# Low parts of the weights by adding DMAs, shorter norm chains and new orders in a two-layer convolution kernel on eight cores

## The chip, the cores and the metric

The kernel runs on all eight cores of one Trainium2 chip. The batch of 128 samples is split, so that each core takes 16 of them and the cores don't talk to each other. The metric is device time in microseconds (us) of the slowest core; lower is better.

## The reference

The input x has shape (128, 1024, 14, 14), float32. There are two layers; `_gn` is a group norm over 32 groups of 32 channels.

```python
# layer 0, on f = _gn(x) as (B, K=1024, S=196)
sq = sum(f * f, axis=1); G = einsum('bks,bkt->bst', f, f)
d2 = maximum(sq[:, :, None] + sq[:, None, :] - 2 * G, 0)
D_ = sqrt(d2) * gauss_dist;  D = D_ / sum(D_, axis=1).reshape(B, S, 1)
M = 1 / S;  up to 10 times: newM = D @ M, stop when mean |newM - M| < 1e-4
x = x + M.reshape(B, 1, 14, 14) * f
# layer 1, on f = _gn(x): each convolution is followed by (y + 1)**2 and a batch norm
h = bn1((conv1x1(f, w1) + 1)**2)      # 1024 -> 256
h = bn2((conv3x3(h, w2) + 1)**2)      # 256 -> 256
h = bn3((conv1x1(h, w3) + 1)**2)      # 256 -> 1024
x = x + h + f
```

## The kernel before

A core works on its 16 samples in eight pairs, and two pairs make a quad. Four slots of `x_ring` hold pairs of x. For precision each operand of a matrix product is split: the high part is the value rounded to a 32-bit format that TensorE reads (`float32r`), the low part is the value less the high part, and a product is high by high, low by high and high by low. ScalarE writes the high parts by a copy that rounds (`f_hi_of`, `w1_hi_of`, `w2_hi_of`, `w3_hi_of`), VectorE the low parts of activations (`f_lo_of`, `points_lo_of`, `h2_lo_of`), GpSimd those of the weights (`w1_lo_of`, `w2_lo_of`, `w3_lo_of`, all through `lows` at L374).

The 3x3 convolution runs on pairs of rows with four points along y (`POINTS`), so that its weights are four sets per half `k` of the input channels: the outer rows g0 and g2 themselves, and the sum and difference of g0 + g2 and g1, which GpSimd forms (`w2_sums_of`). The raw weights wait in slots 2 and 3 of `x_ring`, in `z` and in `h1`, so that later samples are loaded only when they have been split.

Layer 0 of a sample is a chain over all engines: statistics of x (`stat_pieces`, `moments_of`), group sum on TensorE (`sum_group`), variance and scale (`group_var`, `root_var`, `scale_of`), centring in place (`center`), f as high and low part, the gram matrix (`gram`, `corner`), its diagonal (`diag_of`), a copy of high by low (`copy_hl`), rows added (`add_rows`), distances and their roots (`half_distances`, `root_d`), damping by the Gaussian (`damp`), row sums and M (`sum_rows`, `new_m`, `spread_m`, `gain_of`), the product x1 (`x1_of`) and its square (`square_of_x1`) for the second norm. Layer 1 is `conv1`, `square1`, `points_of_rows`, `conv2`, `halves`, `rows_of`, `square2`, `conv3`, `square3`, `add_last`; `u_of` on GpSimd prepares what the last addition adds to.

The order of the work is written out by hand for each engine: a list of calls for the start (layer 0 of samples 0 to 3 and the weights), and `step(q)` for each quad, in which layer 1 of quad q is interleaved with layer 0 of the next four samples. An engine works through its list in order and waits on semaphores between the engines. SyncE issues all DMAs, in one list too.

## Time and profile before

| | |
|---|---|
| median of 3 runs | 390.77 us (389.49 to 390.84) |
| the profiled execution | 389.33 us |
| its span on the slowest core (core 4) | 387.6 us |
| TensorE, VectorE, ScalarE, GpSimd busy | 327.1, 304.3, 243.3, 182.7 us |
| DMA | 30.78 MB, 79 GB/s over the span |

The span goes from the first to the last instruction of a core; the time of an execution has a little more around it. A row of the profile names the line, the engine (PE is TensorE, PEld its weight load, DVE is VectorE, ACT ScalarE, POOL GpSimd, SP SyncE), the operation, what it writes and reads, and a count. "Idle before" is how long the engine had nothing to do ahead of it, and the releaser is what ended that. Operations on GpSimd are timed roughly. PEclk is the granted TensorE clock as a share of the full 2.4 GHz. Busy time counts no waits.

### The profile page before, as it was taken

How to read it: one execution, taken by the hardware profiler on the slowest of the kernel's cores; microseconds unless marked ns; L12 is line 12 of the kernel's file. 1: busy time of each engine (PE TensorE's matmuls, PEld its weight loads, DVE VectorE, ACT ScalarE, POOL GpSimd, SP SyncE). 2: the span in 40 equal slices, each digit the busy share in tenths (PEclk: the TensorE clock that was granted, in tenths of full speed). 3: DMA queues.
4: the chain of work that ended last, by engine and by line, in shares of the span. 5: the costliest groups of instructions: out<-in, count | busy, mean ns of one | idle time of the engine just before them, and what ended most of it. 6: DMA issues, size and time to landing. Idle time of an engine off the chain costs nothing.

```text
span 387.6 us, 5532 instructions; the slowest of 8 cores (384.6 to 387.6 us)
## 1 busy us (share of the span) xinstructions
PE 327.1 (84%) x1904; PEld 320.8 (83%) x1904; DVE 304.3 (79%) x717; ACT 243.3 (63%) x388; POOL 182.7 (47%) x195
## 2 busy tenths in 40 slices
PE   0183573199999999999999899999998999999895
PEld 0182563199999889999999799999997999899895
DVE  2888667787997999997978999989889998453263
ACT  1445546655949886568578966657598675534452
POOL 0076986028993059975000299780002797910000
PEclk9996565578999999889999999989999998999998
DMA  7950004031300002574000023940000044000035
GB/s 178 329 206 1 0 2 167 0 108 42 127 2 0 0 2 86 166 258 158 0 3 0 2 83 106 308 168 2 0 2 0 4 170 163 0 2 0 0 136 197
DMA packets 8811, 30.78 MB, mean 79 GB/s; under 512 B 848, under 2 KB 2256, under 8 KB 8400
## 3 DMA queue, kind: packets, MB, share of 16 engines
q1 hardware_dynamic: 8784, 30.44, 22.6%
q8 instruction: 15, 0.25, 0.3%
q14 instruction: 12, 0.10, 0.1%
HBM read 17.59 MB, written 12.85 MB: 79 GB/s over the span
## 4 chain that ended last, share of the span: by engine, by line
PE 76%; DVE 11%; ACT 7%; issue 2%; DMA 2%; SPq 1%; ACTq 0%; DVEq 0%
PE conv_ps L1182 26%; PE conv_ps L1200 16%; PE conv_ps L1159 10%; PE gram_ps L1086 7%; PE conv_ps L1164 5%; PE corner_ps L1093 4%; PE gram_ps L1100 3%; ACT f_room L435 3%; DVE f_room L791 3%; DMA x_ring<-x 2%; PE gram_ps L1102 2%; DVE x_ring L742 1%; ACT h L477 1%; DVE f_room L864 1%; ACT h L483 1%
## 5 line engine op out<-in xcount | busy, mean ns | idle before, releaser
L343 POOL TENSOR_SCALAR x_ring<-x_ring,u_scale,u_shift 128x196 f32<-128x196 f32 x128 | 123.7, 981 | 15.7 <-DVE f_room L791 15.5
L1182 PE MATMUL conv_ps<-f_room,w 128*128 128x364 f32 (+1 forms) x576 | 104.7, 336 | 2.2 <-DVE f_room L864 2.2
L1182 PEld LDWEIGHTS conv_ps<-f_room,w 128*128 128x128 f32 x576 | 97.9, 188 | 2.7 <-issue 2.7
L1200 PE MATMUL conv_ps<-h_parts,w 128*128 128x392 f32 x384 | 74.3, 347 | 1.4 <-DVE h_parts L889 1.4
L1200 PEld LDWEIGHTS conv_ps<-h_parts,w 128*128 128x128 f32 x384 | 68.6, 191 | 1.8 <-DVE h_parts L889 1.8
L791 DVE SCALAR_TENSOR_TENSOR f_room<-x_ring,scale,f_room 128x1568 fp32r<-128x1568 f32 (+1 forms) x36 | 60.2, 1692 | 5.4 <-ACT f_room L435 5.0
L435 ACT ACTIVATE f_room<-x_ring,scale 128x1568 fp32r<-128x1568 f32 (+1 forms) x36 | 51.2, 1453 | 13.2 <-DVE scale L777 8.2
L330 POOL TENSOR_TENSOR u_scale<-scale,ones 128x2 f32<-128x2 f32 x8 | 9.8, 1231 | 93.7 <-DVE scale L777 93.6
L1159 PE MATMUL conv_ps<-f_room,w 128*128 128x392 f32 x256 | 54.0, 369 | 0.0
L1159 PEld LDWEIGHTS conv_ps<-f_room,w 128*128 128x128 f32 x256 | 51.0, 212 | 0.0
L1086 PE MATMUL gram_ps<-f_room 128*128 128x392 f32 x128 | 30.8, 390 | 18.5 <-DVE f_room L791 18.0
L896 DVE SCALAR_TENSOR_TENSOR x_ring<-z,bn_scale,x_ring 128x392 f32<-128x392 f32 x64 | 38.2, 633 | 7.9 <-ACT z L525 7.9
L1086 PEld LDWEIGHTS gram_ps<-f_room 128*128 128x128 f32 x128 | 26.3, 220 | 20.7 <-issue 20.0
L525 ACT ACTIVATE z<-conv_ps 128x392 f32<-128x392 f32 x64 | 30.4, 492 | 15.2 <-PE conv_ps L1200 15.0
L721 DVE BATCH_NORM_STATS2 pieces<-x_ring 128x6 f32<-128x392 f32 x64 | 31.6, 554 | 8.1 <-DMA x_ring<-x 8.0
L742 DVE CUSTOM_DVE_ANT_1 x_ring<-x_ring,gain 128x1568 f32<-128x1568 f32 x16 | 29.2, 1823 | 4.7 <-ACT gain L467 4.6
L374 POOL TENSOR_TENSOR w<-x_ring,w 128x384 fp32r<-128x384 f32 (+1 forms) x16 | 21.4, 1364 | 20.0 <-ACT w L533 12.3
L459 ACT ACTIVATE f_room<-x_ring 128x1568 fp32r<-128x1568 f32 x16 | 24.2, 1514 | 4.6 <-DVE moments L742 4.4
L1164 PE MATMUL conv_ps<-f_room,w 128*128 128x392 f32 x128 | 27.0, 356 | 0.0
L1164 PEld LDWEIGHTS conv_ps<-f_room,w 128*128 128x128 f32 x128 | 24.5, 203 | 0.0
L424 ACT ACTIVATE x_ring<-x_ring,neg_mean 128x1568 f32<-128x1568 f32 x15 | 23.9, 1591 | 0.0
L374 POOL TENSOR_TENSOR w<-z,w 128x384 fp32r<-128x384 f32 (+1 forms) x7 | 10.6, 1541 | 27.2 <-ACT w L633 21.0
(118 smaller groups left out, 471.3 us busy)
## 6 DMA issues: line engine op xcount, KB each, us to landing
x_ring<-x SPq DMA_DIRECT2D x14, 784.0 KB, 7.4
out<-x_ring SPq DMA_DIRECT2D x14, 784.0 KB, 3.9
x_ring<-weights SPq DMA_DIRECT2D x2, 1152.0 KB, 18.3
x_ring<-x SPq DMA_DIRECT2D x4, 392.0 KB, 6.8
out<-x_ring SPq DMA_DIRECT2D x4, 392.0 KB, 2.5
x_ring<-weights SPq DMA_DIRECT2D x1, 1024.0 KB, 5.8
z<-weights SPq DMA_DIRECT2D x1, 768.0 KB, 8.6
h<-weights SPq DMA_DIRECT2D x1, 256.0 KB, 10.7
```

The costliest lines, as they stand in the source:

```text
L343: last = nc.gpsimd.tensor_scalar(at[:, j], at[:, j], u_scale[:, n % 2:n % 2 + 1], u_shift[:, n % 2, j:j + 1], ALU.mult, ALU.add)
L374: last = nc.gpsimd.tensor_tensor(low[:, at], whole[:, at], high[:, at].bitcast(F32), ALU.subtract)
L435: nc.scalar.activation(f_of(n, 0)[:, js], x_ring[:, n // 2 % SLOTS, n % 2, js], ACT.Identity, scale=scale[norm][:, n // 2 % SLOTS, n % 2:n ...
L721: last = nc.vector.bn_stats(pieces[:, s, a, :], row[:, a])
L742: nc.vector.tensor_tensor_reduce(out=at, in0=at, in1=gain[:, s].unsqueeze(1).to_broadcast([P, CJ, S]), scale=1.0, scalar=0.0, op0=ALU.mult ...
L791: nc.vector.scalar_tensor_tensor(f_of(n, 1)[:, js], x_ring[:, slot, s, js], scale[norm][:, slot, s:s + 1], f_of(n, 0)[:, js].bitcast(F32), ...
L896: nc.vector.scalar_tensor_tensor(at, z[:, j % ZB].rearrange("p (s n) -> p s n", s=2), bn_scale[:, BN_LAST + j:BN_LAST + j + 1], at, ALU.mu ...
L1086: nc.tensor.matmul(gram_ps[s][:, 0:2 * S], f[:, c, 0, 0:P], f[:, c].rearrange("p a n -> p (a n)"), start=c == 0, stop=False, skip_group_ch ...
L1159: nc.tensor.matmul(conv_ps[bank][:, 0:2 * S], w1[:, w, j * MID + m * P:j * MID + (m + 1) * P], fb[0][:, :, j], start=(j == 0 and w == 0), ...
L1164: last = nc.tensor.matmul(conv_ps[bank][:, 0:2 * S], w1[:, 0, j * MID + m * P:j * MID + (m + 1) * P], fb[1][:, :, j], start=False, stop=(j ...
L1182: last = nc.tensor.matmul(to, w2[:, w, i, k, dx * MID + m * P:dx * MID + (m + 1) * P], points_of(q, k, f)[:, i, :, GROUP * (left + dx - 1) ...
L1200: last = nc.tensor.matmul(conv_ps[bank][:, 0:2 * S], w3[:, w, (k * CJ + j) * P:(k * CJ + j + 1) * P], h2_parts[:, f, k, 2 * (pair % 2):2 * ...
```

## The change

It has four parts.

1. The low parts of all weights are no longer subtracted on GpSimd. ScalarE writes the rounded weights a second time with the sign turned into the place of the low part (`w1_neg_of`, `w2_neg_of`, `w3_neg_of`), and a DMA issued from GpSimd adds the whole weights to it (`accum_op=ALU.add`); those of w1, w3 and the outer rows are read from HBM, the sums and differences from SBUF. TensorE waits for the high part and for that DMA.
2. The sums of the 3x3 weights stay on GpSimd, in two functions (`w2_outer_of`, `w2_sums_of`) that stand apart in its list.
3. `group_var` reads its sums from PSUM without a copy, squares the negated mean, and has one step less; `scale_of` has four operations in place of five, `moments_of` two independent ones in place of two that follow each other.
4. All lists are worked out anew: those of the start and those of `step(q)`, on all engines, and what SyncE waits for.

```diff
                 at = W1 + k * W2 // MC
                 sp.dma_start(slots[k][:, 0:W2 // MC], weights[:, at:at + W2 // MC]).then_inc(w2_loaded[k], 16)
-            sp.wait_ge(w2_lo, PT)
+            sp.wait_ge(w2_hi, PT)
+            sp.wait_ge(w2_neg, PT)
+            sp.wait_ge(w2_lo[0][1], 16)
             load(4)
             load(5)
-            sp.wait_ge(w2_lo, 2 * PT)
+            sp.wait_ge(w2_hi, 2 * PT)
+            sp.wait_ge(w2_neg, 2 * PT)
+            sp.wait_ge(w2_lo[1][1], 16)
             sp.dma_start(w3_raw, weights[:, W1 + W2:]).then_inc(w3_loaded, 16)
-            sp.wait_ge(w3_lo, 1)
+            sp.wait_ge(w3_hi, 1)
+            sp.wait_ge(w3_neg, 1)
             load(6)
             load(7)
...
+            def w2_lo_of(i, k):
+                pool.wait_ge(w2_neg, w2_rank(i, k))
+                if POINTS[i] in (1, 2):
+                    whole = point_of_w2(i, k)
+                else:
+                    at = W1 + k * W2 // MC + (0 if POINTS[i] == 0 else 2) * 3 * MID
+                    whole = weights[:, at:at + 3 * MID]
+                nc.gpsimd.dma_start(w2[:, 1, i, k], whole, accum_op=ALU.add).then_inc(w2_lo[k][i], 16)
+
+            def w1_lo_of():
+                pool.wait_ge(w1_neg, 1)
+                nc.gpsimd.dma_start(w1[:, 1], weights[:, 0:W1], accum_op=ALU.add).then_inc(w1_lo, 16)
+
+            def w3_lo_of():
+                pool.wait_ge(w3_neg, 1)
+                nc.gpsimd.dma_start(w3[:, 1], weights[:, W1 + W2:], accum_op=ALU.add).then_inc(w3_lo, 16)
+
+            def w2_outer_of(k):
+
+                pool.wait_ge(w2_loaded[k], 16)
+                for half in range(2):
+                    at = slice(half * 3 * MID // 2, (half + 1) * 3 * MID // 2)
+                    nc.gpsimd.tensor_tensor(w2_ends[k][:, at], w2_raw[k][0][:, at], w2_raw[k][2][:, at], ALU.add
+                                            ).then_inc(w2_sums, 1)
+
             def w2_sums_of(k):
-                pool.wait_ge(w2_loaded[k], 16)
                 if k == 0:
...
-            w1_lo_of()
+            w2_outer_of(0)
             w2_sums_of(0)
-            w2_lo_of(0, 0)
-            w2_lo_of(1, 0)
-            w2_sums_of(1)
             w2_lo_of(2, 0)
             w2_lo_of(3, 0)
+            w2_lo_of(0, 0)
+            w2_outer_of(1)
+            w2_lo_of(1, 0)
+            w2_lo_of(2, 1)
+            w2_lo_of(3, 1)
+            w1_lo_of()
+            w2_sums_of(1)
+            zero_edges()
             w2_lo_of(0, 1)
             w2_lo_of(1, 1)
-            w2_lo_of(2, 1)
-            w2_lo_of(3, 1)
-            zero_edges()
-            w3_lo_of()
             u_terms_of(0)
             u_of(0)
             u_of(1)
+            w3_lo_of()
             u_terms_of(1)
             u_of(2)
...
-            def w2_hi_of(i, k):
-                if i < 2:
+            def w2_whole(i, k):
+                if POINTS[i] in (1, 2):
                     act.wait_ge(w2_sums, 6 * k + 6)
                 else:
                     act.wait_ge(w2_loaded[k], 16)
-                nc.scalar.activation(w2[:, 0, i, k], point_of_w2(i, k), ACT.Copy).then_inc(w2_hi, 1)
+                return point_of_w2(i, k)
+
+            def w2_hi_of(i, k):
+                nc.scalar.activation(w2[:, 0, i, k], w2_whole(i, k), ACT.Copy).then_inc(w2_hi, 1)
+
+            def w2_neg_of(i, k):
+                nc.scalar.activation(w2[:, 1, i, k], w2_whole(i, k), ACT.Copy, scale=-1.0).then_inc(w2_neg, 1)
             def w3_hi_of():
                 act.wait_ge(w3_loaded, 16)
                 nc.scalar.activation(w3[:, 0], w3_raw, ACT.Copy).then_inc(w3_hi, 1)
+
+            def w3_neg_of():
+                act.wait_ge(w3_loaded, 16)
+                nc.scalar.activation(w3[:, 1], w3_raw, ACT.Copy, scale=-1.0).then_inc(w3_neg, 1)
...
                     square1(q, 0, 1)
                 square1(q, 1, 0)
+                if e:
+                    root_var(0, b + 1)
                 points_hi_of(q, 0, 0)
+                if e:
+                    center(0, n)
                 points_hi_of(q, 0, 1)
                 square1(q, 1, 1)
                 if e:
-                    root_var(0, b + 1)
-                    center(0, n)
+                    f_hi_of(0, n)
                 points_hi_of(q, 1, 0)
-                if e:
-                    f_hi_of(0, n)
-                points_hi_of(q, 1, 1)
                 if e:
...
                     last = nc.scalar.activation(w1[:, 0, at], raw, ACT.Copy)
                 last.then_inc(w1_hi, 1)
+            def w1_neg_of():
+                act.wait_ge(w1_loaded, 32)
+                for raw, at in w1_raw:
+                    last = nc.scalar.activation(w1[:, 1, at], raw, ACT.Copy, scale=-1.0)
+                last.then_inc(w1_neg, 1)
+
+            bn_root()
             root_var(0, 0)
             center(0, 0)
             f_hi_of(0, 0, 0)
             f_hi_of(0, 0, 1)
             f_hi_of(0, 1, 0)
+            w1_neg_of()
             f_hi_of(0, 1, 1)
+            copy_hl(0)
             w1_hi_of()
-            copy_hl(0)
             root_d(0)
+            w2_hi_of(2, 0)
+            w2_neg_of(2, 0)
+            w2_neg_of(3, 0)
+            w2_hi_of(3, 0)
+            root_var(0, 1)
+            center(0, 3)
             copy_hl(1)
-            bn_root()
+            f_hi_of(0, 2)
             gain_of(0)
-            root_var(0, 1)
             root_d(1)
-            w2_hi_of(0, 0)
-            center(0, 3)
-            w2_hi_of(1, 0)
-            f_hi_of(0, 2)
-            w2_hi_of(2, 0)
+            w2_neg_of(0, 0)
+            w2_neg_of(1, 0)
             f_hi_of(0, 3)
-            w2_hi_of(3, 0)
+            w2_neg_of(2, 1)
+            gain_of(1)
             copy_hl(2)
             square_of_x1(0)
-            gain_of(1)
+            w2_neg_of(3, 1)
             root_d(2)
+            w2_hi_of(0, 0)
             square_of_x1(1)
-            root_var(1, 0)
-            w2_hi_of(0, 1)
             copy_hl(3)
             center(1, 0)
-            w2_hi_of(1, 1)
-            w2_hi_of(2, 1)
+            root_var(1, 0)
+            gain_of(2)
             root_d(3)
             f_hi_of(1, 0, 0)
-            gain_of(2)
-            square_of_x1(2)
-            gain_of(3)
+            w2_neg_of(0, 1)
             f_hi_of(1, 1, 0)
             f_hi_of(1, 0, 1)
+            gain_of(3)
+            w2_neg_of(1, 1)
             f_hi_of(1, 1, 1)
+            square_of_x1(2)
             square_of_x1(3)
+            w2_hi_of(1, 0)
+            w2_hi_of(2, 1)
+            root_var(1, 1)
             w2_hi_of(3, 1)
-            root_var(1, 1)
+            w2_hi_of(0, 1)
             f_hi_of(1, 2)
+            w2_hi_of(1, 1)
             f_hi_of(1, 3)
+            square1(0, 0, 0)
             w3_hi_of()
-            square1(0, 0, 0)
+            w3_neg_of()
             square1(0, 0, 1)
             for q in range(quads):
...
                 for s in range(2):
                     last = nc.vector.bn_aggr(moments[0][:, s, :], pieces[:, s].rearrange("p a e -> p (a e)"))
                 last.then_inc(moments_chain, 1)
-                dve.wait_ge(moments_chain, 2 * j + 1)
-                nc.vector.tensor_tensor(mean_sq[0][:, :], moments[0][:, :, 0], moments[0][:, :, 0], ALU.mult
-                                        ).then_inc(moments_chain, 1)
-                dve.wait_ge(moments_chain, 2 * j + 2)
-                nc.vector.tensor_tensor(moments[0][:, :, 1], moments[0][:, :, 1], mean_sq[0][:, :], ALU.add
-                                        ).then_inc(moments_done[0], 1)
+                dve.wait_ge(moments_chain, j + 1)
+                for s in range(2):
+                    mean, second = moments[0][:, s, 0:1], moments[0][:, s, 1:2]
+                    last = nc.vector.tensor_scalar(second, mean, mean, second, ALU.mult, ALU.add)
+                last.then_inc(moments_done[0], 1)
             def x1_of(n):
                 s = n % 2
@@ -745,37 +789,32 @@
             def group_var(n, j):
                 dve.wait_ge(group_summed[n], j + 1)
-                nc.vector.tensor_copy(group[n][:, :, :].rearrange("p s e -> p (s e)"), stat_ps[:, 4 * n:4 * n + 4]
-                                      ).then_inc(var_chain[n], 1)
-                dve.wait_ge(var_chain[n], 3 * j + 1)
-
+                sums = stat_ps[:, 4 * n:4 * n + 4].rearrange("p (s e) -> p s e", s=2)
                 share = 1.0 if n == 0 else 1.0 / (CJ * S)
-                nc.vector.tensor_scalar(neg_mean[n][:, j % SLOTS], group[n][:, :, 0], -share, None, ALU.mult
+                nc.vector.tensor_scalar(neg_mean[n][:, j % SLOTS], sums[:, :, 0], -share, None, ALU.mult
                                         ).then_inc(neg_mean_done[n], 1)
-                nc.vector.scalar_tensor_tensor(mean_sq[n][:, :], group[n][:, :, 0], share * share, group[n][:, :, 0],
-                                               ALU.mult, ALU.mult).then_inc(var_chain[n], 1)
-                dve.wait_ge(var_chain[n], 3 * j + 2)
-                nc.vector.tensor_tensor(var[n][:, :], group[n][:, :, 1], mean_sq[n][:, :], ALU.subtract
+                dve.wait_ge(neg_mean_done[n], j + 1)
+                nc.vector.tensor_tensor(mean_sq[n][:, :], neg_mean[n][:, j % SLOTS], neg_mean[n][:, j % SLOTS],
+                                        ALU.mult).then_inc(var_chain[n], 1)
+                dve.wait_ge(var_chain[n], 2 * j + 1)
+                nc.vector.tensor_tensor(var[n][:, :], sums[:, :, 1], mean_sq[n][:, :], ALU.subtract
                                         ).then_inc(var_chain[n], 1)
-                dve.wait_ge(var_chain[n], 3 * j + 3)
+                dve.wait_ge(var_chain[n], 2 * j + 2)
                 nc.vector.tensor_scalar(var[n][:, :], var[n][:, :], 0.0, GN_EPS, ALU.max, ALU.add
                                         ).then_inc(var_done[n], 1)
             def scale_of(n, j):
                 dve.wait_ge(std_done[n], j + 1)
                 nc.vector.reciprocal(rec[n][:, :], std[n][:, :]).then_inc(scale_chain[n], 1)
-                dve.wait_ge(scale_chain[n], 4 * j + 1)
+                dve.wait_ge(scale_chain[n], 3 * j + 1)
                 nc.vector.tensor_tensor(mean_sq[n][:, :], var[n][:, :], rec[n][:, :], ALU.mult
                                         ).then_inc(scale_chain[n], 1)
-                dve.wait_ge(scale_chain[n], 4 * j + 2)
-                nc.vector.tensor_tensor(mean_sq[n][:, :], mean_sq[n][:, :], rec[n][:, :], ALU.mult
-                                        ).then_inc(scale_chain[n], 1)
-                dve.wait_ge(scale_chain[n], 4 * j + 3)
-                nc.vector.tensor_scalar(mean_sq[n][:, :], mean_sq[n][:, :], -0.5, 1.5, ALU.mult, ALU.add
-                                        ).then_inc(scale_chain[n], 1)
-                dve.wait_ge(scale_chain[n], 4 * j + 4)
-                nc.vector.tensor_tensor(scale[n][:, j % SLOTS], mean_sq[n][:, :], rec[n][:, :], ALU.mult
-                                        ).then_inc(scale_done[n], 1)
+                dve.wait_ge(scale_chain[n], 3 * j + 2)
+                nc.vector.scalar_tensor_tensor(mean_sq[n][:, :], mean_sq[n][:, :], -0.5, rec[n][:, :], ALU.mult,
+                                               ALU.mult).then_inc(scale_chain[n], 1)
+                dve.wait_ge(scale_chain[n], 3 * j + 3)
+                nc.vector.scalar_tensor_tensor(scale[n][:, j % SLOTS], mean_sq[n][:, :], 1.5, rec[n][:, :], ALU.add,
+                                               ALU.mult).then_inc(scale_done[n], 1)
             def center(norm, n):
...
                 points_lo_of(q, 0, 0)
                 if e:
-                    group_var(0, b + 1)
+                    scale_of(0, b + 1)
                 points_lo_of(q, 0, 1)
+                if e:
+                    stat_pieces(n + 2, range(0, 2))
                 points_of_rows(q, 1, 0)
                 if e:
-                    scale_of(0, b + 1)
+                    f_lo_of(0, n)
                 points_lo_of(q, 1, 0)
+                if e:
+                    stat_pieces(n + 2, range(2, 4))
                 points_of_rows(q, 1, 1)
                 if e:
-                    f_lo_of(0, n)
-                    stat_pieces(n + 2, range(0, 2))
-                points_lo_of(q, 1, 1)
-                if e:
-                    stat_pieces(n + 2, range(2, 4))
                     f_lo_of(0, n + 1)
-                halves(q, 0)
-                if e:
...
             f_lo_of(0, 1, 0)
-            f_lo_of(0, 1, 1)
             stat_pieces(2, range(0, 2))
             stat_pieces(2, range(2, 4))
             diag_of(0)
             stat_pieces(3, range(0, 2))
+            f_lo_of(0, 1, 1)
+            half_distances(0)
             stat_pieces(3, range(2, 4))
             moments_of(1)
-            half_distances(0)
+            damp(0)
             diag_of(1)
-            damp(0)
+            group_var(0, 1)
+            scale_of(0, 1)
+            center(0, 2)
             new_m(0)
-            group_var(0, 1)
             half_distances(1)
-            scale_of(0, 1)
+            f_lo_of(0, 2)
             damp(1)
-            center(0, 2)
             x1_of(0)
-            f_lo_of(0, 2)
+            new_m(1)
+            diag_of(2)
             f_lo_of(0, 3)
-            diag_of(2)
-            new_m(1)
             half_distances(2)
             x1_of(1)
-            batchnorm()
-            group_var(1, 0)
             damp(2)
             diag_of(3)
-            center(1, 1)
+            new_m(2)
+            group_var(1, 0)
             half_distances(3)
             scale_of(1, 0)
+            center(1, 1)
             damp(3)
-            new_m(2)
-            x1_of(2)
             f_lo_of(1, 0, 0)
             new_m(3)
+            x1_of(2)
             x1_of(3)
             f_lo_of(1, 1, 0)
             f_lo_of(1, 0, 1)
             f_lo_of(1, 1, 1)
             group_var(1, 1)
+            center(1, 2)
             scale_of(1, 1)
-            center(1, 2)
+            batchnorm()
             center(1, 3)
             f_lo_of(1, 2)
...
@@ -1257,32 +1302,34 @@
                 conv3(a, 3, [0])
                 if e:
                     gram(n + 2)
+                conv3(a, 0, [1])
+                if e:
                     corner(n + 2)
+                conv3(a, 1, [1])
+                if e:
                     gram(n + 3)
-                conv3(a, 0, [1])
-                if e:
...
@@ -1291,25 +1338,25 @@
             sum_group(0, 0)
             gram(0)
             corner(0)
+            add_rows(0)
             gram(1)
             corner(1)
-            add_rows(0)
             sum_group(0, 1)
             sum_rows(0)
             add_rows(1)
             spread_m(0)
             gram(2)
+            sum_rows(1)
             corner(2)
-            sum_rows(1)
+            spread_m(1)
             add_rows(2)
-            spread_m(1)
             gram(3)
-            sum_group(1, 0)
             corner(3)
             sum_rows(2)
+            sum_group(1, 0)
+            spread_m(2)
```

What the cut leaves out is more of the same kind: calls within `step(q)` of VectorE, ScalarE and TensorE that change places, and the semaphores.

## Rows read from the trace of the kernel before

**Rows 1.** The page's first line: the span and the cores.
```profile
span 387.6 us, 5532 instructions; the slowest of 8 cores (384.6 to 387.6 us)
```

**Rows 2.** By stretch, busy us: PE, PEld, DVE, ACT, POOL; granted clock; DMA.
```profile
58.00:78.20 20.20, 5.78 (x28) 5.14 (x28) 14.85 (x36) 13.37 (x22) 6.54 (x6) 0.52 0.22 80
...
99.00:179.60 80.60, 78.46 (x476) 77.16 (x476) 73.01 (x176) 57.86 (x94) 56.97 (x68) 0.96 0.25 86
...
259.60:387.60 128.00, 119.71 (x714) 117.94 (x714) 88.46 (x197) 77.92 (x126) 38.14 (x40) 0.98 0.13 51
```

**Rows 3.** TensorE in order of time: start, us, line, work, idle before and releaser.
```profile
42.44 2.95 PE L1086 MATMUL gram_ps<-f_room 128*128 128x392 f32 x8 [8.30 <-DVE f_room L791]
...
72.00 0.80 PE L1100 MATMUL gram_ps<-eye_once_twice,m 128*128 128x128 f32 x2 [3.80 <-DVE m L837]
...
77.65 0.59 PE L1144 MATMUL stat_ps<-moments,const 128*128 128x4 f32 x2 [4.52 <-ACT f_room L459]
78.09 5.16 PE L1159 MATMUL conv_ps<-f_room,w 128*128 128x392 f32 x16
...
136.52 1.67 PE L1086 MATMUL gram_ps<-f_room 128*128 128x392 f32 x8 [1.62 <-DVE f_room L791]
...
179.63 7.94 PE L1182 MATMUL conv_ps<-f_room,w 128*128 128x392 f32 x45 [0.49 <-DVE f_room L864]
```

**Rows 4.** GpSimd's groups by form, 0 to 93.1 us: count, busy, mean ns, idle.
```profile
L374 POOL TENSOR_TENSOR w<-x_ring,w 128x384 fp32r<-128x384 f32 x12 | 16.3, 1386 | 12.4 <-ACT w L533 12.3
L374 POOL TENSOR_TENSOR w<-z,w 128x384 fp32r<-128x384 f32 x4 | 6.9, 1739 | 6.2 <-ACT w L533 6.2
L374 POOL TENSOR_TENSOR w<-x_ring,w 128x512 fp32r<-128x512 f32 x4 | 5.0, 1295 | 7.5 <-ACT w L537 7.5
L369 POOL TENSOR_TENSOR x_ring<-x_ring 128x384 f32<-128x384 f32 x4 | 4.1, 1021 | 0.0
...
L374 POOL TENSOR_TENSOR w<-z,w 128x512 fp32r<-128x512 f32 x3 | 3.8, 1278 | 21.0 <-ACT w L633 21.0
```

**Rows 5.** VectorE in order of time, up to 66 us.
```profile
29.09 1.01 DVE L825 CUSTOM_DVE_ANT_0 d<-d,const 128x196 f32<-128x196 f32 x1 [0.69 <-ACT d L451]
...
40.13 4.67 DVE L791 SCALAR_TENSOR_TENSOR f_room<-x_ring,scale,f_room 128x1568 fp32r<-128x1568 f32 x2 [1.29 <-ACT f_room L435]
...
53.94 0.22 DVE L695 RECIPROCAL bn_std<-bn_std 128x12 f32<-128x12 f32 x1
...
57.47 0.17 DVE L710 TENSOR_TENSOR bn_shift<-bn_in,bn_shift 128x12 f32<-128x12 f32 x1
...
58.28 0.36 DVE L825 CUSTOM_DVE_ANT_0 d<-d,const 128x196 f32<-128x196 f32 x1
...
63.27 0.92 DVE L771 TENSOR_TENSOR mean_sq<-mean_sq,rec_std 128x2 f32<-128x2 f32 x1
```

**Rows 6.** VectorE's groups by form, 99 to 387 us.
```profile
L791 DVE SCALAR_TENSOR_TENSOR f_room<-x_ring,scale,f_room 128x1568 fp32r<-128x1568 f32 x24 | 44.1, 1848 | 2.8 <-ACT f_room L435 2.5
...
L742 DVE CUSTOM_DVE_ANT_1 x_ring<-x_ring,gain 128x1568 f32<-128x1568 f32 x12 | 21.6, 1798 | 0.7 <-ACT gain L467 0.7
...
L771 DVE TENSOR_TENSOR mean_sq<-mean_sq,rec_std 128x2 f32<-128x2 f32 x12 | 2.0, 168 | 0.4
```

**Rows 7.** ScalarE's groups by form, 0 to 93.1 us.
```profile
L435 ACT ACTIVATE f_room<-x_ring,scale 128x1568 fp32r<-128x1568 f32 x4 | 6.3, 1595 | 2.0 <-DVE x_ring L784 2.0
...
L533 ACT ACTIVATE w<-x_ring 128x768 fp32r<-128x768 f32 x6 | 4.9, 828 | 0.0
...
L537 ACT ACTIVATE w<-x_ring 128x2048 fp32r<-128x2048 f32 x1 | 1.9, 1923 | 0.2 <-DMA x_ring<-weights 0.2
...
L633 ACT ACTIVATE w<-z 128x1536 fp32r<-128x1536 f32 x1 | 1.5, 1470 | 0.0
```

**Rows 8.** DMA issues: the weights' loads; minimum, median and maximum to landing at L286.
```profile
x_ring<-weights SPq DMA_DIRECT2D x1, 1024.0 KB, 5.8
...
DMA to landing us min/median/max: 17.0/18.3/19.6
```

185 lines of the change are left out of this document (91 added, 94 removed).

## The prediction

> **What bounds the kernel now.** I first looked at the spans [rows 1]: the cores lie within 3 us of each other, so one core stands for all. Then at busy time by stage [rows 2]. From 99 us on TensorE is busy for 78.46 of 80.60 us of one step over four samples and 119.71 of 128.00 us at the end: the loop is bound by TensorE, and what is idle in it is small. Before that it is not: between 58.0 and 78.2 us TensorE works 5.78 of 20.20 us. Third, TensorE's order of time [rows 3]: the first gram of samples 2 and 3 begins at 42.44 after 8.30 us of idleness, the spread of sample 3 comes at 72.00 after 3.80, and the last group sum at 77.65 after 4.52; right behind it, at 78.09, the first convolution starts. In the loop only 1.62 us ahead of a gram and 0.49 us ahead of the first 3x3 product are lost in each step. So the change can pay only ahead of 78.1 us. The share of busy time (PE 84%) hides this, as it is a mean of two stages.
>
> What makes the start long is read on VectorE and GpSimd. While GpSimd subtracts [rows 4], operations of VectorE that read two operands from SBUF last longer: a product over 2 columns takes 0.92 us at 63.27, its mean later in the run is 0.168 [rows 5, 6]; the damping of 196 columns takes 1.01 at 29.09 and 0.36 at 58.28; two low parts of f take 4.67 us where later ones have a mean of 1.85 each. They wait for one whole GpSimd instruction, about 1 us. Eight batch-norm operations, the first at 53.94 and the last at 57.47, stand in the middle of this and cost 3.7 us.
>
> **What the change removes.** GpSimd loses 24 subtractions: 16 of 384 columns for w2 (16.3 + 6.9 us [rows 4]), 8 of 512 for w1 and w3 (two groups of 5.0 and 3.8 us, and one more of 1.3): 33.3 us. What stays is 12 sums of about 1.02 us, 12 us in all. By order of the waits they fall at about 25 to 31, 38 to 41 and 50 to 55 us. VectorE loses a copy and a step of the scale chain in each norm (0.2 us each with its handover), one step in the moments.
>
> **What it adds.** ScalarE writes the negated rounded weights: 1.47 us for three quarters of w1 and so 2.0 for all of it, 8 x 0.83 for w2, 1.92 for w3 [rows 7], 10.6 us in all, of which some 8.7 ahead of the first convolution. Before, ScalarE was busy 13.37 of the 20.20 us up to 78.2 [rows 2]. GpSimd now issues ten adding DMAs, for which the trace has no row. Bounds: a plain load of 1024 KB lands in 5.8 us [rows 8]; the pair of 1152 KB in 17.0 and 19.6 us from issue, queued behind all loads of x. Adding needs more, so 5.8 us per MB is the lower end and 19.6 the upper one. I take that even the upper end is hidden, the cover being the chain from sample 0 to sample 3: w1's is issued at about 47 us and needed at 67. Without that cover each us of it is a us of the end.
>
> **The walk through the start**, with TensorE at its low clock (granted 0.52 in 58 to 78 [rows 2]: time divided between 1.2 and 2.4 GHz), durations as in the rows and handovers of 0.1 us.
> - To sample 0's distances. Two steps less in the first chains bring f 0.3 us forward. The negated w1 (2.0 us) stands ahead of the last quarter of f on ScalarE, so the gram of sample 1 comes later; but the rows of sample 0 are added ahead of it (at 25.1 us), and its sum goes out at 30.2, about 1 us earlier than now.
> - To the gram of sample 2. The variance of pair 1 is now ahead of the new m of sample 0: started at 30.6, scale ready at 32.45, centred at 33.4. ScalarE's high part [1.6 us, rows 7] follows at 33.6 instead of behind two roundings of w2. The low part on VectorE waits for the distances of sample 1 (35.35 to 35.95), takes 1.85 and ends at 37.8. Gram at 37.95 instead of 42.44 [rows 3]: 4.5 us won.
> - To the spread of sample 3. Gram 2 to 40.9 (2.95 us [rows 3]), corner to 43.0, rows added 44.85 to 46.7 (behind a gain and a copy on ScalarE), gram 3 to 49.65, corner to 51.0, spread of sample 2 to 53.6, rows of sample 3 to 55.5, distances 56.15, roots 57.25, damping to 58.4 behind the scale and the centring, low part of f (0.95) and new m to 59.9, spread at 60.05. That is 22.1 us for 29.56 before: 3.7 for the batch-norm operations, which now run behind the low parts of f, 2.5 for a scale chain whose steps took up to 0.92 us beside GpSimd [rows 5] and take 0.2 alone with their handovers, the rest by order.
> - To the convolution. Products for samples 2 and 3 (1.8 each [rows 6]) to 61.7 and 63.5; ScalarE has a negation (0.83) and a high part of f ahead of the two squares (1.6 each with their sums [rows 7]) and ends at 66.4. Group sum at 66.45, convolution at 67.05. This part is 7.0 us and was 6.1.
>
> Sum: 78.1 - 67.05 = 11.1 us (4.5 at the gram, 7.5 at the spread, 0.8 lost behind it). Two things are taken off. GpSimd's outer and inner sums at 38 to 41 and 50 to 55 can each hold an operation of VectorE for 0.75 us (0.92 - 0.168): I count two, 1.5 us; bounds 0 and 3. And ScalarE has 3.8 us of w3 ahead of the second square of conv 1; the load of w3 is issued when the last rounded w2 exists, about 71.9, and lands 5.8 later, at 77.7 at best, so that these end at 81.5 to 82.7, and the square that opens the 3x3 product comes 0.3 to 1.3 us late: I take 0.7. What remains is 8.9 us.
>
> **The loop.** Each part of a step was moved on all engines. The gram of sample n + 2 still stands behind the same four products of conv 3 and still waits for f, whose room becomes free only with the last 3x3 product; its 1.62 us stay. The 0.49 us ahead of the first 3x3 product stay too, since the square, the four row differences and the low part stand in the same order behind the third conv 1. Centring of f (1.6 us) moved ahead of the second pair of points: these come 1.2 us later and are needed 3.2 us after the first. The last points of a step, behind two low parts of f and a pair of statistics, come at 193.0 in the times of the second step, and TensorE wants them at 193.9: 0.9 us of cover, three times. Without it the step would lose what goes over. I take 0; bounds -1 and +2 over the three steps. The loads of samples 4 and 5 now wait for the fourth rounded point of w2, about 67.1, and land at 75 (1.5 MB at 5.8 us per MB [rows 8]) while their statistics begin at 76: hidden, and 2 us of ScalarE's lateness would uncover it, though TensorE has 15 us of conv 1 in hand. The low part of w3 is issued behind u of samples 0 and 1 (16 operations, some 1 us each), at about 88, and needed only behind all 3x3 products, after 110.
>
> **Against the profile's own time.** Span 387.6 - 8.9 = 378.7; that execution took 389.33 us, 1.7 beside the span, and the median of the runs is 390.77. So 390.77 - 8.9 = 381.9 us.
>
> **A page against it.** VectorE's centrings, 1.0 us for 1568 columns, lie beside the DMAs that GpSimd issues. The Trainium skill (SBUF — State Buffer, "Door 1" box on SWDGE, "Who interferes with whom") says that descriptors of such a DMA can't be written while VectorE is in a two-port mode. By it, each of the seven DMAs ahead of conv 1 waits up to one centring: 7 us over 36, and with the cover above the sum stays; where each costs more it becomes the third rival. No row of before shows such a DMA.
>
> **Rivals.**
> - *The adding DMAs are slow* (0.11, slower than before). Six w2 parts (2.36 MB) from about 31 us and w1's 1.05 MB behind them must land before conv 1. For 67 they have 36 us, 95 GB/s; a plain load moves 1.05 MB in 5.8, 181 GB/s. At a third of that rate (60 GB/s) they end at 31 + 57 = 88, conv 1 starts 9.9 us later than now: 400. It decides at 78.1, that is 72 GB/s over 47 us. For it speaks that three streams touch SBUF or HBM where a load has two; against it, that half the plain rate would still do (31 + 38 = 69: only 2 us of the win). The Trainium skill (Collectives: The Full Stack, "The bandwidth ceiling") says that an adding DMA costs a second read, not the arithmetic, and halves the rate; that is the case of 69, and puts the time at 384.
> - *Half of it comes* (0.22): the locks are not gone, as the sums stay and u of the first samples now runs from 71 on beside the low parts of f, and ScalarE's 8.7 us stretch the chain from 50 to 67. 4 to 5 us are left: 386.3.
> - *GpSimd's queue is late* (0.06): its second sums stand behind seven DMA issues, and ScalarE's negated points wait for them at 58. From 31 it has 27 us for seven issues and 6 us of sums: 3 us each. At 4 it costs 7 us: 389, no change.
> - *The loop gets worse* (0.04): the points come late by 1.5 us in each of three steps, 386.
> - The forecast (0.57): 379 to 384.5.
>
> **Numbers.** 0.5% (2 us, about what a measurement of this kernel tells from no change) is 388.8 to 392.7. Faster: forecast, half and the loop's case, 0.83; same: GpSimd's queue and the near side of slow DMAs, 0.07; slower 0.10. The range reaches from 11.1 + 1 us won (378.5) to the upper end of the half case, 388.5; forecast, half and loop lie in it.
>
> **What would show it.** First conv 1 at 67 to 69 us; gram of sample 2 near 38; products over 2 columns near 0.17 us in 56 to 67; the step still 80 us with a gap of 1.6 at the gram; GpSimd busy some 33 us less, ScalarE 10.6 more. I am wrong if TensorE's first conv 1 waits for a DMA, if ScalarE waits long for GpSimd's second sums, or if steps grow past 81 us.

## The result, and the profile after

The kernel after takes 382.09 us (median of 8 runs, 380.85 to 383.18), the kernel before, run beside it, 390.02. The ratio is 0.979, with a 95% interval of 0.977 to 0.981: 8 us less. The forecast was 381.9. All times and ratios from here on leave out executions in which the cores of one die (four of the eight) ran at a lower clock and took some per cent longer.

In the profiled execution after (382.18 us) the span is 380.4 us; its slowest core is core 6 where it was core 4 before. The rows of TensorE on that core, in order of time, show the start as [rows 3] did (start, us, line, work, idle time before it):

```profile
38.63 2.96 PE L1127 MATMUL gram_ps<-f_room 128*128 128x392 f32 x8 [1.78 <-DVE f_room L830]
...
46.40 1.67 PE L1127 MATMUL gram_ps<-f_room 128*128 128x392 f32 x8
...
53.74 0.38 PE L1166 MATMUL gram_ps<-ones,d 128*68 128x1 f32 x2 [4.72 <-DVE d L866]
...
62.07 0.80 PE L1141 MATMUL gram_ps<-eye_once_twice,m 128*128 128x128 f32 x2 [0.87 <-DVE m L876]
...
68.48 0.59 PE L1185 MATMUL stat_ps<-moments,const 128*128 128x4 f32 x2 [5.29 <-ACT f_room L473]
68.93 5.57 PE L1201 MATMUL conv_ps<-f_room,w 128*128 128x392 f32 x16
...
90.99 6.52 PE L1225 MATMUL conv_ps<-f_room,w 128*128 128x392 f32 x36 [0.63 <-DVE f_room L905]
...
172.02 1.29 PE L1225 MATMUL conv_ps<-f_room,w 128*128 128x392 f32 x6 [0.16 <-DVE f_room L905]
```

The gram of sample 2 starts at 38.63 for 42.44, the first convolution at 68.93 for 78.09, 9.2 us earlier (9.3 as a mean of the eight cores). The first 3x3 product starts at 90.99; before it was 99.06 on its core, so 8.1 us are left of that: the first convolution runs 1.0 us longer, and the gap ahead of the 3x3 product is 0.63 us for 0.50. From there to the end it is 289.4 us, and was 288.5 (289.4 and 289.2 as means of the eight cores).

The stages (columns as in [rows 2]) say the same: the steps are what they were.

```profile
58.00:78.20 20.20, 11.46 (x46) 11.18 (x47) 18.83 (x44) 18.10 (x25) 6.66 (x7) 0.58 0.53 145
...
90.99:172.02 81.03, 78.98 (x476) 77.31 (x477) 72.48 (x168) 57.83 (x94) 47.93 (x51) 0.96 0.32 101
172.02:252.26 80.24, 77.92 (x476) 76.27 (x477) 71.90 (x168) 57.62 (x94) 35.79 (x39) 0.98 0.24 81
```

One wait is new. TensorE stands 4.72 us ahead of the row sums of sample 2, for the damping. On VectorE (start, us, line, work) the last damping product of that sample lasts 4.47 us, where it takes 0.22 for samples 1 and 3 (and 1.03 for sample 0, beside earlier sums); it is so on every core of this execution:

```profile
49.22 4.47 DVE L866 TENSOR_TENSOR d<-d,const 68x68 f32<-68x68 f32 x1
```

GpSimd is at that time in the four inner sums of k = 1, right behind two DMA issues:

```profile
47.98 0.87 POOL L372 DMA_DIRECT2D w<-weights  x1 [3.81 <-ACT w L554]
48.52 1.22 POOL L376 DMA_DIRECT2D w<-weights  x1
49.08 1.69 POOL L398 TENSOR_TENSOR z<-x_ring 128x384 f32<-128x384 f32 x1
50.12 1.59 POOL L400 TENSOR_TENSOR x_ring<-x_ring 128x384 f32<-128x384 f32 x1
51.07 1.58 POOL L398 TENSOR_TENSOR z<-x_ring 128x384 f32<-128x384 f32 x1
52.02 1.57 POOL L400 TENSOR_TENSOR x_ring<-x_ring 128x384 f32<-128x384 f32 x1
```

A record begins 0.95 us after the one before but lasts 1.6. Where nothing stands ahead of them the same sums have records of 1.0 (runs 5 and 12), so I read the other 0.65 us as waiting in line. The product starts with the first sum and ends with the last, at 53.69 and 53.59. The kernel before had no row for adding DMAs; here they are (KB each, median us from issue to landing, of the stretch up to 130 us; the third line is w3's plain load, as in [rows 8]):

```profile
w<-weights POOLq DMA_DIRECT2D x2, 1024.0 KB, 12.5
...
w<-weights POOLq DMA_DIRECT2D x4, 384.0 KB, 6.1
x_ring<-weights SPq DMA_DIRECT2D x1, 1024.0 KB, 6.9
...
w<-z POOLq DMA_DIRECT2D x2, 384.0 KB, 3.9
```

The 12.5 us are the middle of two transfers: w1's took 11.5 us (10.6 to 12.0 on the eight cores), w3's 13.5.

### The profile page after: what moved, and what is told of

Read it like the earlier page. It is cut to its first block, busy times and chain, and to the rows that moved or that the text cites. A ratio compares the mean times of both kernels' runs of the same rounds, so it can differ in the third digit from the quotient of the medians.

```text
span 380.4 us, 5510 instructions; the slowest of 8 cores (378.2 to 380.4 us)
## 1 busy us (share of the span) xinstructions
PE 328.3 (86%) x1904; PEld 320.7 (84%) x1904; DVE 297.2 (78%) x685; ACT 252.1 (66%) x399; POOL 159.3 (42%) x181
## 4 chain that ended last, share of the span: by engine, by line
PE 70%; DVE 14%; ACT 9%; DMA 4%; issue 2%; SPq 1%; ACTq 0%; DVEq 0%
PE conv_ps L1225 27%; PE conv_ps L1244 15%; PE gram_ps L1127 7%; PE conv_ps L1201 6%; PE corner_ps L1134 4%; DVE f_room L830 3%; PE gram_ps L1141 3%; PE conv_ps L1206 3%; ACT f_room L449 2%; DMA x_ring<-x 2%; DMA x_ring<-weights 2%; PE gram_ps L1143 2%; DVE pieces L766 1%; DVE d L866 1%; DVE x_ring L937 1%
## 5 line engine op out<-in xcount | busy, mean ns | idle before, releaser
L1225 PE MATMUL conv_ps<-f_room,w 128*128 128x364 f32 (+1 forms) x576 | 106.2, 339 | 2.0 <-DVE f_room L905 1.9
L1244 PE MATMUL conv_ps<-h_parts,w 128*128 128x392 f32 x384 | 75.1, 346 | 1.4 <-DVE h_parts L930 1.4
L830 DVE SCALAR_TENSOR_TENSOR f_room<-x_ring,scale,f_room 128x1568 fp32r<-128x1568 f32 (+1 forms) x36 | 59.4, 1669 | 5.0 <-ACT f_room L449 5.0
L340 POOL TENSOR_TENSOR u_scale<-scale,ones 128x2 f32<-128x2 f32 x8 | 3.9, 490 | 112.5 <-DVE scale L816 105.1
L937 DVE SCALAR_TENSOR_TENSOR x_ring<-z,bn_scale,x_ring 128x392 f32<-128x392 f32 x64 | 39.0, 647 | 6.7 <-ACT z L540 6.6
L786 DVE CUSTOM_DVE_ANT_1 x_ring<-x_ring,gain 128x1568 f32<-128x1568 f32 x16 | 28.4, 1788 | 1.1 <-ACT gain L481 1.1
L1185 PEld LDWEIGHTS stat_ps<-moments,const 128*128 128x128 f32 x32 | 6.2, 227 | 20.5 <-issue 12.7
L1185 PE MATMUL stat_ps<-moments,const 128*128 128x4 f32 x32 | 6.1, 262 | 18.9 <-DVE moments L778 13.6
## 6 DMA issues: line engine op xcount, KB each, us to landing
w<-weights POOLq DMA_DIRECT2D x2, 1024.0 KB, 12.5
```

The lines of the kernel that those rows point to most:

```text
L786: nc.vector.tensor_tensor_reduce(out=at, in0=at, in1=gain[:, s].unsqueeze(1).to_broadcast([P, CJ, S]), scale=1.0, scalar=0.0, op0=ALU.mult ...
L830: nc.vector.scalar_tensor_tensor(f_of(n, 1)[:, js], x_ring[:, slot, s, js], scale[norm][:, slot, s:s + 1], f_of(n, 0)[:, js].bitcast(F32), ...
L937: nc.vector.scalar_tensor_tensor(at, z[:, j % ZB].rearrange("p (s n) -> p s n", s=2), bn_scale[:, BN_LAST + j:BN_LAST + j + 1], at, ALU.mu ...
L1225: last = nc.tensor.matmul(to, w2[:, w, i, k, dx * MID + m * P:dx * MID + (m + 1) * P], points_of(q, k, f)[:, i, :, GROUP * (left + dx - 1) ...
L1244: last = nc.tensor.matmul(conv_ps[bank][:, 0:2 * S], w3[:, w, (k * CJ + j) * P:(k * CJ + j + 1) * P], h2_parts[:, f, k, 2 * (pair % 2):2 * ...
```

## The experiments

Theory 1 is the one that the prediction opens with: GpSimd's subtractions held VectorE, the adding DMAs took them off, and the win comes from that. (Its sum gives them only 2.5 us by name.) Theory 2: the order of the lists in the start brings the win, whoever makes the low parts. A second question is what the 4.47 us cost.

The runs fell on three chips. On the first (runs 1 to 4) the kernel before took 390.8 us, on the second (runs 5 to 8) 385.75, on the third (runs 9 to 12) 385.9. So ratios, each to the kernel before on its chip, are compared; on the third, the kernel after was run again as the measure.

**1. The sums of k = 1 later**, behind the third damping product.

```diff
             w1_lo_of()
+            pool.wait_ge(damped, 3)
             w2_sums_of(1)
```

> The changed kernel, in which GpSimd's four inner sums of the second half of w2 wait until sample 2 is damped. Theory (the shared port): in the changed kernel the second product of the damping of sample 2 took 4.47 us instead of 0.22, as it was held for all four sums, and this lies on the path to the first convolution. Here the damping takes 0.5 us in all, later VectorE operations are held for at most 1 us each, the first product of conv 1 starts at 65.5 to 67 us instead of 68.9, and the time is 379 to 381 us. Rival (another wait ends just as late, or the sums hold as much where they now stand): conv 1 starts at 68.5 to 69.5, time 381.5 to 383.

378.74 us, ratio 0.969 (0.967 to 0.971) for 0.979: 4 us more won. The product takes 0.22 and the first convolution starts at 64.32, 4.6 us earlier (3.8 as a mean of the eight cores). On the slowest core, core 3, 2.2 us of that go again ahead of the 3x3 product; here TensorE and then ScalarE:

```profile
87.44 7.97 PE L1226 MATMUL conv_ps<-f_room,w 128*128 128x392 f32 x36 [2.85 <-DVE f_room L906]
```
```profile
77.11 1.92 ACT L559 ACTIVATE w<-x_ring 128x2048 fp32r<-128x2048 f32 x1 [4.46 <-DMA x_ring<-weights]
```

Two squares of the first convolution stand behind ScalarE's copies of w3, and these behind the load. On core 3 GpSimd's sums have records of 1.00 us at 0.96, and the one operation of VectorE that they hold, on 2 columns, lasts 1.00 (it reads a single operand, as does the scale step of 0.92 us at 64.23 in the kernel before: two inputs are not needed to be held). On the other seven cores the records are 1.20 to 1.25 us, and the next product over 2 columns, 0.17 us alone, lasts 1.46 to 2.17 us, until the last sum ends. So the hold of a whole run of sums has only moved to an operation that costs less.

**2. The adding DMAs alone**, in the lists of before: ScalarE writes each negated part ahead of the plain one, GpSimd issues an adding DMA where it subtracted.

> The kernel before with its own lists, in which the low parts alone are made in the new way: ScalarE's negated copy stands right beside each rounded copy, GpSimd issues the adding DMA where it subtracted. Theory (the port): some 6 to 8 us by which VectorE's small operations were held in 27 to 67 us go away, ScalarE's 10 us more take back 2 to 4; conv 1 starts at 73 to 75 instead of 78.1, time 386 to 387.5. Rival (the gain is one of order alone, ScalarE's copies cost what the port gives): conv 1 at 77.5 to 80, time 389 to 392.

394.52 us, ratio 1.010 (1.008 to 1.012): slower than before, by more than the rival's 392. The low parts of f of samples 2 and 3 now last longer than in [rows 5], for they are held through all six sums of k = 1 (39.42 to 45.5 us), which follow a DMA issue:

```profile
40.82 8.09 DVE L804 SCALAR_TENSOR_TENSOR f_room<-x_ring,scale,f_room 128x1568 fp32r<-128x1568 f32 x2 [2.75 <-ACT f_room L442]
```

The gram of sample 2 moves from 42.44 to 47.29. Against theory 1: without subtractions the start is no shorter in the old order. It isn't a clean test, since the new hold and ScalarE's extra copies, put where the old ones stood, are both in it.

**3. Batch norm later**: the kernel before, `batchnorm()` moved behind `scale_of(1, 1)`.

> The kernel before with the eight batch-norm operations alone moved behind the second norm of samples 2 and 3. Theory as in the prediction: their 3.7 us are on the path, conv 1 starts at 74.5 to 75.5, time 387. Rival: behind them VectorE would have waited for the corner of sample 3, which ends at 57.1, so that only the time from there to 58.7 is on the path: conv 1 at 76 to 77, time 388.5 to 389.5.

390.31 us, ratio 0.999 (0.997 to 1.000). From the gram of sample 2 to the first convolution it is 34.55 us for 35.65 (1.2 us less as a mean of the eight cores). `group_var` stood behind batch norm; now it waits 2.11 us for its group sum:

```profile
54.23 0.16 DVE L748 COPY group<-stat_ps 128x4 f32<-128x4 f32 x1 [2.11 <-PE stat_ps L1144]
```

So some 1.2 us of the 3.7 lay on the path.

**4. The old steps**: the kernel after with the three `step(q)` of before.

> The changed kernel with the three lists of a step (VectorE, ScalarE, TensorE) of the kernel before; the start is the changed one. From the first 3x3 product to the end the trace before shows 288.5 us and the changed one 289.4. Theory (the new step costs 0.2 to 0.5 us each, as its group sum now waits for the moments between two products of conv 1): here 288.5 again, time 0.5 to 1 us below the changed kernel, 381 to 381.6. Rival (the difference is the core's clock and noise): 289 to 289.8, time 382.

382.87 us, ratio 0.980 (0.978 to 0.982): the new steps bring nothing that can be measured, and cost nothing.

**5. The sums apart**: each inner sum of k = 1 waits until the one before has ended.

```diff
-                    pool.wait_ge(w2_sums, 6 * k + half + 1)
+                    pool.wait_ge(w2_sums, 6 * k + 2 + 2 * half)
                     nc.gpsimd.tensor_tensor(w2_sum[k][:, at], ...)
+                    pool.wait_ge(w2_sums, 6 * k + 3 + 2 * half)
                     nc.gpsimd.tensor_tensor(w2_ends[k][:, at], ...)
```

> The kernel after with one wait added between each two of the four inner row sums of k = 1 on GpSimd, so that each is sent only when the one before it has ended; when the first one starts and what else is computed stay as they are. In the kernel after, the damping product of sample 2 (d<-d,const, 68x68, a VectorE operation with two inputs in SBUF, 0.22 us when nothing is in its way) lasts 4.47 us: from the first of the four sums to the end of the last. Theory A (what holds it is the run of sums that already wait on GpSimd: their records last 1.6 to 1.7 us at a distance of 0.95): with gaps between the sums it is let through after one of them, about 1.0 to 1.3 us, later two-input operations may be held once each, and the kernel is 2 to 4 us faster than the kernel after, about 378 to 380, ratio to before 0.968 to 0.973. Theory B (any four sums one behind the other hold it, queued or not): the 4.47 us stay, the sums take 0.2 to 0.5 us more because of the waits, and the time is 382 to 383 us, ratio 0.978 to 0.981.

378.29 us, ratio 0.980 (0.978 to 0.983). By itself this lies in theory B's range, which was set from the first chip; the kernel after has 0.987 on the third chip, with the same time for before, so that it is some 2.7 us less, though the two were not on one chip. The trace decides by itself. First VectorE, then GpSimd, core 4:

```profile
48.99 1.64 DVE L867 TENSOR_TENSOR d<-d,const 68x68 f32<-68x68 f32 x1
```
```profile
48.85 1.68 POOL L398 TENSOR_TENSOR z<-x_ring 128x384 f32<-128x384 f32 x1
50.62 0.99 POOL L401 TENSOR_TENSOR x_ring<-x_ring 128x384 f32<-128x384 f32 x1
51.69 1.00 POOL L398 TENSOR_TENSOR z<-x_ring 128x384 f32<-128x384 f32 x1
```

The product is held by the first sum alone and ends with it. The sums are the same, at almost the same time; only the line in front of GpSimd is gone. The product takes 1.63 to 1.66 us on all eight cores. Theory A of this run has the mechanism; its 1.0 to 1.3 us for the product were too small, as the first sum itself still stands behind a DMA issue.

**6. The copies of w3 later**, the plain one behind square (0, 0, 1), the negated one behind (0, 1, 0).

```diff
             square1(0, 0, 0)
-            w3_hi_of()
-            w3_neg_of()
             square1(0, 0, 1)
+            w3_hi_of()
...
                 square1(q, 1, 0)
+                if q == 0:
+                    w3_neg_of()
```

> The kernel after with ScalarE's two copies of the last weights moved: the plain one behind the second square of conv1 (0, 0, 1), the negated one behind the first square of the second pair (0, 1, 0), so that no square of conv1 stands behind the wait for their load (2.84 us in the kernel after). Theory A (the wait is almost covered: TensorE stands only 0.63 us ahead of the 3x3 product): 0.3 to 0.8 us faster than the kernel after, about 381.5 us, and the 3x3 product starts with a gap of less than 0.3 us. Theory B (the wait of 2.84 us is all on the path): 2 to 3 us faster, 379 to 380. If the loads of samples 6 and 7, which stand behind both copies, come too late for the statistics in the first step, it is slower than the kernel after.

385.25 us, ratio 0.998 (0.997 to 1.000): the whole win gone. Both theories missed, and the sentence behind them came true. SP's loads of samples 6 and 7 wait for the negated copy (issued at 89.07 for 84.63); VectorE, core 2, then stands at their statistics, and TensorE behind it:

```profile
96.35 1.04 DVE L767 BATCH_NORM_STATS2 pieces<-x_ring 128x6 f32<-128x392 f32 x2 [3.21 <-DMA x_ring<-x]
```
```profile
90.99 6.39 PE L1226 MATMUL conv_ps<-f_room,w 128*128 128x392 f32 x36 [0.95 <-DVE f_room L906]
100.70 2.95 PE L1128 MATMUL gram_ps<-f_room 128*128 128x392 f32 x8 [3.33 <-DVE f_room L831]
```

The cores differ by 12 us (372.5 to 384.3), as the load's time does: the statistics waited 0.37 us on core 4 and 3.35 on core 7.

**7. Both**: 1 and 6 together.

> The kernel after with both: the sums of k = 1 wait for the third damping product, as in the earlier run with the sums later (378.74 us), and ScalarE's copies of the last weights stand behind the squares of conv1. In the earlier run TensorE stood 2.85 us ahead of the 3x3 product, because both squares of the product ahead of it stood behind the load of the last weights. Theory A (the two stalls are in one chain, and the second opened only when the first one went): the gap of 2.85 us goes almost whole, 2.3 to 2.8 us faster than that run, 376 to 376.5 us, ratio to before 0.961 to 0.964. Theory B (behind the copies something else ends the wait, the squares of the second pair or VectorE's points): at most 1 us faster than that run, 377.7 us or more.

380.32 us, ratio 0.986 (0.984 to 0.987). The gap of 2.85 us ahead of the 3x3 product shrinks to 0.96, but the gram behind it stands 3.63 us for the same late load. The ratio fits theory B, but neither theory named this wait.

**8. The short chains alone**, in the kernel before.

> The kernel before with the shorter norm chains alone (moments, group variance read straight from PSUM, scale in four operations for five), all orders and the row sums as before. The walk of the prediction gave the chains a fifth of a microsecond here and there (one operation of 0.16 to 0.22 us less in each scale and each group variance, two of them in line ahead of the spread of sample 3). Theory A (they are small and partly hidden): 0.2 to 1 us faster than before, ratio 0.997 to 1.000. Theory B (in before the scale's operations were held by GpSimd's sums for 0.92 us each, so one held operation fewer counts): 1 to 2 us faster, ratio 0.995 to 0.997.

Ratio 0.999 (0.997 to 1.000): theory A, at its small end. This is in the old order; in the new one the short chains weren't tried apart.

**9. The kernel after again**, on the third chip.

> The changed kernel itself, unaltered, on the same chip as the three beside it, as the measure for them (382.09 us and a ratio of 0.979 to before where it was measured first). Expected of both theories: the ratio again 0.977 to 0.981; where the chip grants its TensorE a higher clock, as the one of the runs e5 to e8 did (0.95 for 0.92), both times are lower and the ratio moves by at most 0.005.

380.59 us, ratio 0.987 (0.985 to 0.990). The expectation missed: from the result above to this chip the kernel before went from 390.0 to 385.9 us, the kernel after only from 382.1 to 380.6. (Run 4, on the first chip, stands at 0.980.) What makes the difference is open. On seven cores the damping product is held for 4.47 us as before; on core 2, where the gram of sample 3 ran at the lower clock (2.96 us) and the product came 0.96 us after the first sum began, only 1.03, and that core starts the first convolution 1.7 to 3.8 us before the others. Its sums (first two lines) and its product (third):

```profile
48.58 1.91 POOL L398 TENSOR_TENSOR z<-x_ring 128x384 f32<-128x384 f32 x1
50.45 1.00 POOL L400 TENSOR_TENSOR x_ring<-x_ring 128x384 f32<-128x384 f32 x1
```
```profile
49.54 1.03 DVE L866 TENSOR_TENSOR d<-d,const 68x68 f32<-68x68 f32 x1
```

Core 0 of run 4 and core 6 of run 6 show the same: 1.03 us, the gram at 2.96.

**10. The sums later, and w3's copies together behind square (0, 0, 1)**, ahead of (0, 1, 0).

> The kernel after with the sums of k = 1 waiting for the third damping product, and both copies of the last weights behind the square of conv1 (0, 0, 1) but ahead of the next square, (0, 1, 0), so that the loads of samples 6 and 7 start as soon as in the kernel with the sums alone later. With the negated copy one square further back they landed 3 us too late for VectorE's statistics, and TensorE stood 3.1 to 3.6 us ahead of the Gram product on the cores that showed it. Theory A (the load is the only thing that was late): no stall of more than 0.5 us at the statistics, TensorE's gap ahead of the 3x3 product 0.9 to 1.6 us for 2.85, 1 to 2 us faster than with the sums alone later: ratio to before 0.964 to 0.967. Theory B (the load is late even so, since what it waits for on the queue is the last weights' own transfer of 6.9 us and the copies behind it): as slow as the kernel with the split copies or slower, ratio 0.972 or more.

375.39 us, ratio 0.973 (0.971 to 0.974): by the ratios 5.7 us faster than the kernel after on the same chip, 10.6 than before, the fastest of all. Relative to the kernel after it is 0.985, run 1 was 0.990, so the copies bring some 1.7 us, as theory A had it; the ratio to before lies outside its range only because the chip's ratio for the kernel after does. The gap ahead of the 3x3 product is 1.2 to 2.3 us, the wait at the statistics at most 0.8. The hold is still there. On all eight cores the product over 2 columns lasts 1.46 to 2.16 us; here VectorE and GpSimd, core 0:

```profile
51.76 2.16 DVE L798 TENSOR_TENSOR mean_sq<-neg_mean 128x2 f32<-128x2 f32 x1
```
```profile
51.72 1.22 POOL L398 TENSOR_TENSOR z<-x_ring 128x384 f32<-128x384 f32 x1
52.67 1.21 POOL L400 TENSOR_TENSOR x_ring<-x_ring 128x384 f32<-128x384 f32 x1
```

**11. The low parts of w1 and w2 subtracted on GpSimd**, as before, in the lists of after; the plain copies stand where the negated ones stood, ScalarE's second copies are left out, and w1's subtraction goes ahead of the sums. The short chains of the kernel after stay in.

```diff
-            nc.gpsimd.dma_start(w2[:, 1, i, k], whole, accum_op=ALU.add).then_inc(w2_lo[k][i], 16)
+            lows(w2[:, 1, i, k], point_of_w2(i, k), w2[:, 0, i, k], 2).then_inc(w2_lo[k][i], 1)
```

> The kernel after with its lists and short chains, but the low parts of conv1's and the 3x3 weights subtracted on GpSimd again, as before (w1's ahead of the sums, the 3x3 ones where the adding transfers are issued), and ScalarE's negated copies replaced by the plain ones at their places, the later plain copies left out; the last weights keep their adding transfer. Theory A (the adding transfers are what frees VectorE of GpSimd's port, the lists alone do nothing): the gain goes, 0.99 to 1.01 of before, conv1 starts at 74 us or later, and VectorE's two-input operations from 26 to 60 us show holds of 1 us and more. Theory B (the lists and the sums in pieces carry the gain): within 2 us of the kernel after, ratio 0.975 to 0.985.

378.85 us, ratio 0.981 (0.980 to 0.983): by the ratios 2.3 us faster than the kernel after, the intervals don't touch. GpSimd is busy 185.4 us again. First VectorE, a scale chain held as in [rows 5]; then TensorE, core 2:

```profile
57.05 0.92 DVE L804 SCALAR_TENSOR_TENSOR mean_sq<-mean_sq,rec_std 128x2 f32<-128x2 f32 x1
58.00 0.92 DVE L807 SCALAR_TENSOR_TENSOR scale<-mean_sq,rec_std 128x2 f32<-128x2 f32 x1
```
```profile
40.41 2.95 PE L1118 MATMUL gram_ps<-f_room 128*128 128x392 f32 x8 [1.99 <-DVE f_room L821]
...
53.93 0.31 PE L1141 MATMUL gram_ps<-eye_once_twice,hl 128*128 128x128 f32 x1
...
61.91 0.80 PE L1132 MATMUL gram_ps<-eye_once_twice,m 128*128 128x128 f32 x2 [0.84 <-DVE m L867]
...
68.77 5.57 PE L1192 MATMUL conv_ps<-f_room,w 128*128 128x392 f32 x16
```

The first convolution starts at 68.77, as in the kernel after. From the gram of sample 2 to the spread of sample 3 it is 21.5 us, before 29.56, with every subtraction of w1 and w2 in place. This is theory 2, and the fall of theory 1. (One thing is left out of the balance: the last weights keep their adding DMA.)

Where the 2.3 us come from is less clear. As a mean of the eight cores the first convolution starts at 68.4, and in run 9 at 67.6, so they are not won in the start; but the cores lie closer together, 374.7 to 376.0 us for 373.3 to 378.3. And the long hold is gone too: the sums of k = 1 come behind subtractions, at 54 us, and the damping product of sample 2 lasts 1.01 to 1.03 us. Run 5, which keeps the adding DMAs and loses the hold, has 0.980 on its chip. So these 2.3 us are the price of the swap as it was made, with the sums right behind a DMA issue. That adding DMAs cost anything without that hold isn't shown.

**12. The adding DMA of w1 late**, behind the fourth damping product.

> The kernel after with the adding transfer of conv1's weights (1,024 KB, 12.5 us from issue to landing, issued at 48.5 us) issued behind the fourth damping product, at some 58 to 60 us, where nothing on VectorE waits for it. Theory A (it has slack until conv1, and past that the delay is paid one for one): it lands at 70.5 to 73 us, conv1's first product starts then instead of at 68.9, and the kernel is 1.5 to 4 us slower than the kernel after. Theory B (alone on the queues it takes less, 6 to 8 us, as the plain load of the same size took 5.8 to 6.9): no change within 1 us.

379.86 us, ratio 0.984 (0.982 to 0.986), not to be told from the kernel after. Issued at 56.3 us for 48.5, it lands as the first convolution is due: TensorE waits 0.2 to 0.9 us on five cores. It takes 7.9 to 9.0 us where it took 10.6 to 12.0, near theory B's 6 to 8. On core 7:

```profile
63.73 0.58 PE L1186 MATMUL stat_ps<-moments,const 128*128 128x4 f32 x2 [5.29 <-ACT f_room L474]
65.26 0.99 PE L1202 MATMUL conv_ps<-f_room,w 128*128 128x392 f32 x2 [0.94 <-issue]
```

Without it in front, the sums have records of 1.61, 0.99, 0.98 and 0.99 (core 4), and the damping product lasts 1.01 to 1.03 on all cores. What that wins is lost ahead of the 3x3 product, where the gap is 0.4 to 3.5 us: the load of w3 takes 9.4 us (core 4) for 6.9, beside the adding DMAs.

## Why the prediction was right, and where not

**The total, the place and most landmarks were right.** 381.9 against 382.09. The win itself was 7.9 us (from 390.02, beside it) and not 8.9 (from 390.77). It lies ahead of the first convolution, and the loop gives and takes nothing (run 4): the steps are 81.0 and 80.2 us. Gram of sample 2 predicted at 37.95, found at 38.63; spread of sample 3 at 60.05 without holds, found at 62.07; convolution at 67.05 and 1.5 more for holds, that is 68.55, found at 68.93. ScalarE is busy 8.8 us more, for 10.6.

**The cause was wrong.** "What makes the start long" was put down to GpSimd's subtractions and to batch norm. Run 2 takes the subtractions out in the old order and is 1% slower; run 11 puts those of w1 and w2 back in the new order and is 2.3 us faster than the kernel after. The steps of the walk were read from the new lists, and it is these that pay. That is why the walk came out although its reason didn't. Of the 7.5 us up to the spread it gave 3.7 to batch norm (run 3: about 1.2, and hardly any time), and 2.5 to a scale chain freed of GpSimd (run 11 keeps it held, at 0.69, 0.92 and 0.92 us, and is as far at 61.91). "The rest by order" was 1.3 and is nearly all, with the short chains in it, which brought 0.1% in the old order (run 8). Which of the moved calls carries it wasn't tried one by one. In the trace of before TensorE has the group sum ahead of `corner(3)` and VectorE has batch norm, the group variance and the damping of sample 2 ahead of the diagonal of sample 3, so that the rows of sample 3 are added at 60.07; in run 11 at 53.93. The row of the kernel before:

```profile
60.07 0.44 PE L1109 MATMUL gram_ps<-eye_once_twice,hl 128*128 128x128 f32 x1 [0.62 <-ACT hl L442]
```

**The held operations were mis-sized, and luck hid it.** "I count two, 1.5 us; bounds 0 and 3." It was one, with 4.25 us more than its 0.22, beyond the bound, since a hold was taken to last one GpSimd instruction. Run 1 gets back 3.8 us at the convolution (mean of the eight cores) and 4.0 of time, run 5 some 3.0 (against run 9) and 2.7. The walk was too long by about as much: without holds it has the convolution at 67.05, and run 1, without this hold, starts it at 63.9 (mean of the eight cores). Part of that is the gram of sample 3, which ran at full clock (1.67 us for 2.95). That the forecast met the time within 0.2 us comes from two errors of some 3 us that cancel, and from the 0.75 us by which the kernel before was faster beside it. GpSimd's busy time fell by 23.4 us, not 33: each sum's record lasts up to 1.7 us, and ten DMA issues of 0.6 to 1.2 are in it.

**The adding DMAs** took 11.5 us (w1) and 13.5 us (w3) for 1 MB where the plain load of the same size in the same trace takes 6.9: 1.7 and 2.0 times. They were hidden as assumed, with cover: w1's, issued at 48.52, is there at about 60, 9 us ahead of the first convolution; run 12 takes 8 us of the cover and loses less than 1. That rival (slow DMAs) needed 72 GB/s over all; w1's transfer has 91, with others in flight. The Trainium skill (Collectives: The Full Stack, "The bandwidth ceiling") has an adding DMA at half the rate; the trace agrees, with 1.7 and 2.0, though in run 12 w1's took only 7.9 to 9.0 us, 1.1 to 1.3 times. The rival of the late queue is out: an issue takes 0.6 to 1.2 us, not 3. DMA issues that wait for VectorE's centrings, for which the prediction cites the Trainium skill (SBUF — State Buffer; the box stands in the section "SBUF: two separate sides"), hardly arose: of the nine issues ahead of the first convolution one overlaps a centring (32.76 us), by 0.2 us.

**The wait for w3** was foreseen, "0.3 to 1.3 us late", and is there: ScalarE waits 2.84 us for the load, and the gap ahead of the 3x3 product is 0.42 to 1.20 us on the eight cores, before at most 0.50. It grows when the start gains (2.85 on the slowest core of run 1). That the load behind it, of samples 6 and 7, has no more than about 4 us of cover was not seen.

## What to carry to other kernels

When a change swaps an operation for another and also reorders the lists, run the old operation in the new order before crediting the swap: here the swap as made cost 2.3 us and the new lists, with the short chains in them, won it all. Look at GpSimd's records beside their spacing: where they last longer than the distance to the next, they stand in line, and a VectorE operation with two SBUF inputs that meets them can be held until the last has ended. A wait between them, or a start behind an operation that the path needs, gets most of it back. And before you move a copy off a critical engine, list the loads that wait for its semaphore: the copy of w3 moved by 4.4 us cost 4 us through a load two queues away.

## What the runs showed of the hardware

A VectorE product that takes 0.22 us alone lasted 4.47 us beside four GpSimd sums in line (records of 1.6 us at 0.95), 1.64 us with waits between the sums, 1.02 where the later sums' records were 0.99 (run 12), and two low parts of f took 8.09 us beside six sums with records of 1.3. A product over 2 columns, 0.17 us alone, lasted 1.46 to 2.17 us beside sums with records of 1.2 (runs 1 and 10), to the end of the last sum. The Trainium skill (SBUF — State Buffer, "Who interferes with whom") calls the port that the two share an exclusive lock, and has an operation of VectorE with two SBUF inputs contend with GpSimd; both agree with the runs. That it can stay with GpSimd over several instructions is what the 4.47 us add. On core 2 of run 9 the product came 0.96 us into such a run and was let in after the first sum (1.03 us). The later sums there have records of 1.00, so no line stood; whether the product's late arrival broke the line up, or it was gone before, is open.

The same two kernels stood at 0.979 (0.977 to 0.981) in one measurement and at 0.987 (0.985 to 0.990) in another, on another chip. With the first alone, the second would have looked like a miss of 3 us.
